# Decoder layer on eight cores: whole-unit score steps, mask on TensorE, host-transposed context, dummy matmuls in gaps, new orders

## The edit

- Tokens, context and output lie in DRAM as the core holds them, and the context arrives transposed: the transposes on TensorE and their copies are gone. The loads are shared by two queues and ordered anew; the query and key weights of ATT are second on the first queue.
- `relative` and `scores` run for a whole unit at a time (both halves), with one signal for the unit.
- For three of the eight `relative` halves the mask is added by TensorE (a bf16 identity times a bf16 mask, accumulated in PSUM), and ScalarE copies the result out; for the others VectorE adds it as before.
- The value matmuls write each head group to the rows where it is wanted, so four copies per attention become two. The XATT keys are masked straight from PSUM, in two halves, without the raw copy.
- Six of the eight XATT score halves are first copied out by ScalarE. Of the ATT subtractions four go to VectorE, of the XATT subtractions five to GpSimd. Two expert units run `up` and the GELU in two halves.
- 21 single matmuls of zeros (bf16, together 7,808 columns) stand between the real ones from the first norm to the XATT scores; nine, not ten, run ahead of the first transpose.
- The call lists of all engines, the PSUM banks and the choice of engine for small steps are new.

```diff
...
+COPIED = [(0, 0), (0, 1), (1, 0), (1, 1), (2, 1), (3, 1)]
+SPLIT = [2, 3]
...
+    x_in = dram_in("x", (128, NU, D))
+    ctx_in = dram_in("ctx", (D, NT))
...
+        def gelus(u, h):
+
+            return sum(2 if v in SPLIT else 1 for v in range(u)) + (h + 1 if u in SPLIT else 1)
...
             load_tokens(0)
+            load_weights(ATT, 0)
             load_weights(XATT, 0)
-            load_tokens(1)
-            load_down_weights()
-            load_weights(ATT, 0)
-            load_weights(XATT, 1)
+            load_weights(ATT, 1)
             load_up_weights()
-            load_weights(ATT, 1)
-            load_row()
             write_relative(0, 0)
             write_relative(0, 1)
             write_relative(1, 0)
-            write_relative(1, 1)
             read_relative(0, 0)
             read_relative(0, 1)
+            write_relative(1, 1)
+            read_relative(1, 0)
...
+            def sum_columns(a):
+                once(table_landed, 16)
+                pool.wait_ge(values_cleared[a], 1)
+                g.tensor_copy(V[a][:, :, :, 2 * HD:VW].rearrange("p b g z -> p (b g) z"),
+                              side.unsqueeze(1).broadcast_to([128, BC * NG, 2])).then_inc(values_cleared[a], 1)
...
+            def mask():
+                once(table_landed, 16)
+                A.copy(ident16[:, :], ident).then_inc(mask_made, 1)
+                A.copy(mask16[:, :], maskneg).then_inc(mask_made, 1)
...
+            def relative(u, h):
+                act.wait_ge(relative_done, u + 1)
+                A.copy(relst[:, u, h, 0:HALF].rearrange("p (c k) -> p c k", c=2),
+                       pair("relative", u, h)).then_inc(by_engine["relative",]["act"], 1)
...
+            load_table()
+            load_tokens(1)
+            load_context()
+            load_weights(XATT, 1)
+            load_row()
+            load_down_weights()
             prime(ACT.Exp)
-            load_table()
-            load_context(1)
...
+            def masked_keys(a, h, made):
+
+                return v.scalar_tensor_tensor(Km[a][:, :, h * NT // 2:(h + 1) * NT // 2],
+                                              made.unsqueeze(1).broadcast_to([128, NK, NT // 2]), bcol[:, a, 1:2],
+                                              kmask.unsqueeze(2).broadcast_to([128, NK, NT // 2]), ALU.add, ALU.mult)
+
+            def keys(h):
+                once(table_landed, 16)
+                dve.wait_ge(keys_done, h + 1)
+                masked_keys(ATT, h, ps[:, bank("keys", h), 0:NT // 2]).then_inc(by_engine["keys",]["dve"], 1)
+
+            def cross_keys(h):
+                once(table_landed, 16)
+                dve.wait_ge(cross_keys_done, h + 1)
+                masked_keys(XATT, h,
...
+                elif (u, h) in COPIED:
+                    scored = raw[:, u, h, :].rearrange("p (c k j) -> p c k j", c=2, j=S)
...
+            def warm(b, n, width=512):
 
                 take([b])
-                once(constants_made, 2)
+                once(constants_made, 1)
                 for k in range(n):
-                    m.matmul(ps[:, b, :], zeros[:, 0:128], zeros[:, :], start=True, stop=True)
...
-                for u in range(NU):
-                    last = m.matmul(ps[:, bank("values", a), tokens(u)], (xT, cxT)[a][:, tokens(u)], wv[a], start=True,
-                                    stop=True)
+                split = wv[a].rearrange("p (g z d) -> p g z d", z=2, d=HD)
+                for b in range(BC):
+                    for z in range(2):
+                        last = m.matmul(ps[64 * z:64 * z + 64, bank("values", a), b * S:(b + 1) * S],
+                                        (xT, cxT)[a][:, b * S:(b + 1) * S], split[:, :, z, :], start=True, stop=True)
                 last.then_inc(values_done[a], 1)
...
+            def relative(u):
+                for h in range(2):
+                    b = bank("relative", u, h)
+                    take([b, b + 1], at(("relative",), 2 * u + h))
                 once(relative_keys_made, 1)
                 once(*at(("queries", ATT), u))
-                for r in (2 * h, 2 * h + 1):
-                    last = m.matmul(ps[:, b + r % 2, 0:NK * S], Q[32 * r:32 * r + 32, tokens(u)],
-                                    relw[32 * r:32 * r + 32, :, :], start=True, stop=True)
+                masked = [PLACE["relative",][2 * u + h] == "act" for h in range(2)]
+                for h in range(2):
+                    if masked[h]:
+                        once(mask_made, 2)
+                        for c in range(2):
+                            m.matmul(ps[:, bank("relative", u, h) + c, 0:NK * S], ident16[:, :],
+                                     mask16[:, :].unsqueeze(1).broadcast_to([128, NK, S]), start=True, stop=False)
+                for r in range(NK):
+                    last = m.matmul(ps[:, bank("relative", u, r // 2) + r % 2, 0:NK * S], Q[32 * r:32 * r + 32, tokens(u)],
+                                    relw[32 * r:32 * r + 32, :, :], start=not masked[r // 2], stop=True)
                 last.then_inc(relative_done, 1)
 
-            def scores(a, u, h):
...
+            def scores(a, u):
+                for h in range(2):
+                    b = bank("scores", a, u, h)
+                    if a == ATT:
+                        take([b, b + 1], (relative_added, 2 * u + h + 1))
+                    elif (u, h) in COPIED:
                         take([b, b + 1], (scores_copied, COPIED.index((u, h)) + 1))
                     else:
                         take([b, b + 1], at(("subtract", a), 2 * u + h))
-                    for k in range(NK):
-                        once(*at(("cross_keys",), k))
+                if a == ATT:
+                    once(*at(("keys",), u // 2))
+                else:
+                    once(*at(("cross_keys",), u // 2))
                 once(*at(("queries", a), u))
-                for r in (2 * h, 2 * h + 1):
+                for r in range(NK):
+                    b = bank("scores", a, u, r // 2)
                     for par in range(2):
                         c = (2 * u + par) * S
                         last = m.matmul(ps[64 * par:64 * par + 64, b + r % 2, 0:NK * S], Q[32 * r:32 * r + 32, c:c + S],
...
-                once(centred_moved, 1)
+            def up(u, h=None):
+                once(*at(("centred",), 0))
                 once(*at(("norm_T", FFN), u))
-                m.matmul(whole("up", u), xT[:, tokens(u)], w1c[:, :], start=True, stop=True).then_inc(up_done, 1)
+                if h is None:
+                    take([bank("up", u)], (gelu_done, gelus(u, 1)))
+                    m.matmul(whole("up", u), xT[:, tokens(u)], w1c[:, :], start=True, stop=True).then_inc(up_done, 1)
+                else:
+                    take([bank("up", u, h)], (gelu_done, gelus(u, h)))
+                    m.matmul(ps[:, bank("up", u, h), 0:256], xT[:, tokens(u)], w1c[:, h * 256:(h + 1) * 256],
+                             start=True, stop=True).then_inc(up_done, 1)
 
...
-            warm(7, 10)
+            warm(1, 9)
             norm_T(ATT, 0)
-            centred_gate()
+            warm(1, 1)
+            warm(1, 1, 192)
             norm_T(ATT, 1)
             queries(ATT, 0)
+            warm(2, 1, 448)
             queries(ATT, 1)
-            keys(0)
-            relative(0, 0)
-            relative(0, 1)
-            relative(1, 0)
-            relative(1, 1)
-            scores(ATT, 0, 0)
-            scores(ATT, 0, 1)
+            warm(2, 1, 320)
+            relative(0)
+            relative(1)
             norm_T(ATT, 2)
             norm_T(ATT, 3)
-            context_T(0)
-            context_T(1)
+            keys(0)
+            cross_keys(0)
             queries(ATT, 2)
+            values(XATT)
+            relative(2)
+            queries(ATT, 3)
+            relative(3)
+            warm(2, 1)
+            warm(2, 1, 128)
+            scores(ATT, 0)
+            scores(ATT, 1)
             keys(1)
-            queries(ATT, 3)
-            values(XATT)
             values(ATT)
             centred()
-            cross_keys()
-            relative(2, 0)
-            relative(2, 1)
-            relative(3, 0)
-            relative(3, 1)
-            scores(ATT, 1, 0)
-            scores(ATT, 1, 1)
-            scores(ATT, 2, 0)
             scores_T(ATT, 0, 0)
             scores_T(ATT, 0, 1)
-            scores(ATT, 2, 1)
+            cross_keys(1)
+            warm(5, 1, 384)
             attend(ATT, 0, 0)
             attend(ATT, 0, 1)
-            scores(ATT, 3, 0)
+            scores(ATT, 2)
             scores_T(ATT, 1, 0)
+            warm(1, 1, 256)
             outputs_T(ATT, 0)
+            warm(1, 1)
+            warm(1, 1, 320)
+            scores_T(ATT, 1, 1)
             project(ATT, 0)
             attend(ATT, 1, 0)
-            scores_T(ATT, 1, 1)
+            warm(4, 1, 320)
             attend(ATT, 1, 1)
+            scores(ATT, 3)
+            scores_T(ATT, 2, 0)
```

(102 more changed lines are left out.)

604 lines of the change are left out of this document (290 added, 314 removed).

## The computation

```python
def attn(x, Wq, bq, Wk, bk, Wv, bv, Wo, bo, rel_key):
    q, k, v = (split_heads(x @ W + b) for W, b in ((Wq, bq), (Wk, bk), (Wv, bv)))
    scores = einsum('bhid,bhjd->bhij', q, k)
    rel = einsum('bhid,pd->bhip', q, rel_key)
    bias = take_along_axis(rel, clip(j - i + p - 1, 0, p - 1), axis=3)
    logits = where(j <= i, (scores + bias) * hd ** -0.5, -inf)
    return merge(softmax(logits) @ v) @ Wo + bo

def xattn(q, k, v, Wq, bq, Wk, bk, Wv, bv, Wo, bo):
    Q, K, V = split_heads(q @ Wq.T + bq), split_heads(k @ Wk.T + bk), split_heads(v @ Wv.T + bv)
    return merge(softmax(einsum('bhqd,bhkd->bhqk', Q, K)) @ V) @ Wo.T + bo

def ffn(x, Wg, bg, W1, W2):              # 8 experts of rank 64, best 2
    gates, idx = top_k(x @ Wg.T + bg, 2)
    h = gelu(einsum('nd,erd->enr', x, W1))
    eout = 2.0 * einsum('enr,edr->ned', h, W2)
    return sum(softmax(gates) * take(eout, idx))

x = x + attn(layernorm(x))
x = x + xattn(layernorm(x), ctx, ctx)
x = x + ffn(layernorm(x))
```

## The kernel as it stood

| what | value |
|---|---|
| time, median of 3 runs | 87.84 us (87.58 to 88.28) |
| time of the profiled execution | 87.62 us |
| its span on the slowest core (core 0) | 86.0 us |
| spans of the 8 cores | 83.5 to 86.0 us |
| busy TensorE matmul | 72.0 us (84%) |
| busy VectorE | 54.9 us (64%) |
| busy ScalarE, GpSimd | 29.2 us, 27.1 us |
| chain that ended last | TensorE 58%, VectorE 15%, issue 9%, DMA 8% |
| mean granted TensorE clock of the cores | 0.777 to 0.841 |

### One profiled run, no edit

One profiled execution on the slowest core, in us unless ns is written; L12 is line 12 of the kernel. 1 busy time (PEld: TensorE's weight loads), 2 busy tenths in 40 slices (PEclk: granted clock), 3 DMA queues, 4 the chain that ended last, 5 costly groups with the idle time before them and its releaser, 6 DMA issues.

```text
span 86.0 us, 2636 instructions; the slowest of 8 cores (83.5 to 86.0 us)
## 1 busy us (share of the span) xinstructions
PE 72.0 (84%) x892; PEld 46.2 (54%) x892; DVE 54.9 (64%) x167; ACT 29.2 (34%) x64; POOL 27.1 (31%) x50
## 2 busy tenths in 40 slices
PE   1982599999954999979679999999779889989990
PEld 0312464499622544547343476775466676547770
DVE  3746247420879998213296983559998989797541
ACT  2400146045940005020210222561444269785400
POOL 4047243000030436300304934212220205796600
PEclk9999999999999555555555555699999999999999
DMA  0969500979205768850000000000000000000112
GB/s 0 228 136 283 200 15 0 360 200 114 75 8 159 224 241 248 216 148 7 0 0 0 0 8 4 11 0 0 11 0 0 8 0 8 0 0 4 30 30 61
DMA packets 5644, 6.53 MB, mean 76 GB/s; under 512 B 640, under 2 KB 3456, under 8 KB 5632
## 3 DMA queue, kind: packets, MB, share of 16 engines
q1 hardware_dynamic: 4944, 5.97, 24.2%
q10 hardware_dynamic: 688, 0.41, 2.4%
HBM read 3.95 MB, written 2.42 MB: 74 GB/s over the span
## 4 chain that ended last, share of the span: by engine, by line
PE 58%; DVE 15%; issue 9%; DMA 8%; POOL 3%; SPq 2%; POOLq 1%; ACT 1%; DVEq 1%; ACTq 0%
PE ps L1116 11%; PE ps L1107 9%; DMA wall<-W 8%; PE ps L1131 8%; PE ps L1086 5%; PE ps L1077 4%; PE ps L1145 4%; DVE negm L732 3%; PE ps L1046 3%; PE ps L1175 2%; PE ps L1034 2%; PE ps L1140 2%; PE ps L1070 2%; DVE relst L709 2%; DVE SS L740 2%
## 5 line engine op out<-in xcount | busy, mean ns | idle before, releaser
L540 ACT ACTIVATE PT<-ps 128x512 f32<-128x512 f32 x16 | 9.6, 597 | 27.2 <-PE ps L1116 27.1
L1116 PE MATMUL ps<-tab,SS 128*128 128x128 f32 x64 | 13.9, 356 | 1.8 <-DVE SS L740 1.5
L1116 PEld LDWEIGHTS ps<-tab,SS 128*128 128x128 f32 x64 | 9.2, 179 | 6.1 <-issue 6.0
L382 POOL TENSOR_TENSOR rstd<-mv,nhalf 128x1 f32<-128x1 f32 x12 | 6.7, 558 | 18.1 <-DVE mv L656 17.9
L1107 PE MATMUL ps<-Km,Q 32*64 32x256 f32 x128 | 11.7, 557 | 0.2 <-ACT Q L530 0.2
L407 POOL TENSOR_TENSOR SS<-SS,negm 128x512 f32<-128x512 f32 x8 | 8.3, 1042 | 10.9 <-DVE negm L732 10.8
L1131 PEld LDWEIGHTS ps<-V,PT 128*32 128x32 f32 x512 | 7.0, 133 | 5.3 <-issue 5.3
L1131 PE MATMUL ps<-V,PT 128*32 128x18 f32 x512 | 8.3, 204 | 1.0 <-ACT PT L540 0.8
L1086 PE MATMUL ps<-relw,Q 32*128 32x256 f32 x32 | 6.5, 593 | 2.3 <-DVE relst L709 2.2
L709 DVE TENSOR_TENSOR relst<-ps,tab 128x512 f32<-128x512 f32 x8 | 5.2, 684 | 2.4 <-PE ps L1086 2.4
L1086 PEld LDWEIGHTS ps<-relw,Q 32*128 32x128 f32 x32 | 3.2, 264 | 5.6 <-issue 5.4
(11 more groups left out here) (83 smaller groups left out, 114.2 us busy)
## 6 DMA issues: line engine op xcount, KB each, us to landing
rel_scratch<-relst SPq DMA_DIRECT2D x8, 264.0 KB, 2.7
relsh<-rel_scratch SPq DMA_DIRECT2D x16, 128.0 KB, 3.5
wall<-W SPq DMA_DIRECT2D x4, 128.0 KB, 6.8
w<-W SPq DMA_DIRECT2D x2, 256.0 KB, 7.1
cx<-ctx ACTq DMA_DIRECT2D x2, 128.0 KB, 4.6
X<-x SPq DMA_DIRECT2D x2, 128.0 KB, 4.0
out<-yst SPq DMA_DIRECT2D x4, 64.0 KB, 1.5
tab<-table ACTq DMA_DIRECT2D x1, 141.0 KB, 5.0
```

What stands on the lines that cost most here:

```text
L382: g.tensor_tensor(rstd[:, u:u + 1], mv[:, u, 1:2], nhalf[:, :], ALU.pow).then_inc(deviation_done[a], 1)
L540: A.activation(PT[a][:, u, h, :], whole("scores_T", a, u, h), ACT.Exp, scale=HD ** -0.5 if a == ATT else 1.0).then_inc(exponentials_done[a ...
L1116: last = m.transpose(ps[:, b, k * 128:(k + 1) * 128], SS[a][:, u, h, k * 128:(k + 1) * 128], ident)
```

## A guess before measuring

Bounds: loads then TensorE first, TensorE at half clock in the middle, VectorE from 60 us, TensorE at the end. The terms 1 + 1.8 + 3 = 5.8 us gave 82.0 us, range 77.5 to 86.5 us.

## Measured

Faster: a run takes 17.4% less time than it did.

The changed kernel took 72.34 us (median of 4 runs, 72.02 to 72.71) against 87.71 us (87.35 to 88.28) for the kernel before beside it. The ratio is 0.826, with a 95% interval of 0.819 to 0.834: 15.4 us faster. The profiled execution took 72.02 us, with spans of 67.2 to 70.5 us and mean granted clocks of 0.975 to 1.000 (before: 83.5 to 86.0 us and 0.777 to 0.841).

The account below looks back on a forecast made before the run.

Parts of the forecast that it names:

- The start, 1 us: At the kernel's start: with the query weights second in their queue the norm becomes the limit, about 1 us earlier.
- the transposes and key masking, 1.8 us: In the front: context transposes (0.85 us) and key masking on VectorE (0.99 us) leave the chain, together 1.8 us.
- I expect the dummies to hold the clock only for part of that stretch: From 30 to 50 us, TensorE at clock 0.50: full clock could shrink 20 us to about 15; 3 us counted.
- I count nothing there, nor in the expert layer: From 60 to 70 us and expert layer: five subtractions leave VectorE but return as slower GpSimd ones and ScalarE copies; nothing counted.
- The strongest case for slower: Clock falls anyway, dummies (about 6.7 us) mostly precede real work, half scores wait for whole units: about 90 us; slower 0.11.

## Afterwards

### Why the prediction was wrong

The prediction had the direction and missed the size: 5.8 us forecast, 15.4 us measured, below its range.

**The main cause of the outcome.** Two causes are the largest that the runs show, and each was undone alone in the changed kernel: the new order of the front (4.9 us lost without it) and the spread of the elementwise work of self-attention (ATT) over the engines (6.0 us lost). The gain lies in the two stretches where they act: the front, up to the first exponential, and the ATT stretch behind it, which the kernel before runs at half clock. Sixteen exponentials on ScalarE mark the way; the fifth is the first of unit 2 of ATT and the sixteenth the last of cross-attention (XATT). Means of the eight cores of the profiled executions, in us:

| kernel | to the 1st | 1st to 5th | 5th to 16th | 16th to the end |
|---|---|---|---|---|
| before | 31.4 | 16.1 | 21.2 | 15.8 |
| changed | 22.8 | 9.1 | 21.9 | 15.0 |
| changed, no dummies in gaps | 23.7 | 8.7 | 20.8 | 14.8 |
| changed, old front order | 27.3 | 9.8 | 21.4 | 15.0 |
| changed, old ATT split | 23.3 | 12.0 | 23.4 | 15.3 |
| changed, old XATT split | 23.0 | 9.0 | 29.1 | 14.7 |
| changed, both old splits | 23.5 | 12.0 | 29.6 | 15.1 |
| before, new loads | 29.2 | 16.1 | 21.3 | 16.1 |

8.6 us were gained up to the first exponential, 7.0 from there to the fifth, and 0.1 in all behind it.

In the front, the order is the largest piece that was measured. With the keys, values and centring put ahead of the relative steps of units 2 and 3 again, as in the kernel before, the changed kernel took 77.25 us, 4.9 us more, and its first exponential came 4.5 us later. The new loads alone, in the kernel before, brought it 2.2 us earlier. What the clock gave here is not parted from that: the mean of a core was 0.74 to 0.93 ahead of the first exponential before, and 0.93 to 1.00 in the changed kernel.

From the first to the fifth exponential, the spread of ATT's elementwise work over the engines is the largest piece that was measured. With the mask on VectorE for all halves and the ATT subtractions all on GpSimd, the changed kernel took 78.3 us, 6.0 us more, and this stretch 12.0 us. TensorE waited 2.8 us for a norm that stood in GpSimd's list behind a late subtraction. The step from 16.1 to 12.0 us is not parted further: the orders, the whole-unit steps, the PSUM banks and the clock changed together there.

The spread of XATT's work is needed by the new orders, but is no gain of its own over the kernel before. With ScalarE's copies left out and all XATT subtractions on VectorE the changed kernel took 79.4 us, 7.1 more, all of it between the fifth and the sixteenth exponential; TensorE waited 3.2 us for a score bank that VectorE freed late. The kernel before has the same old split in lists laid out for it, and is through that stretch in 21.2 us. So the 84.0 us with both old splits back, 11.7 of the 15.4, say that split and orders hang together, and not that the split brought 11.7. These losses overlap (11.7 and 4.9 are more than 15.4) and are no shares of the gain. The value matmuls with fewer copies and the XATT keys masked from PSUM were not tried alone.

**The start, 1 us, and the transposes and key masking, 1.8 us.** This is one of the two steps that failed: 2.8 us were summed up for the front, and 8.6 came. The sum had no term for the order of the work ahead of the first exponential, which is worth 4.5 us there. The start itself was too small as well: on core 0 the first query matmul moved from 10.17 to 7.72 us, 2.4 and not 1 us, as the transpose of the first norm came earlier too (6.67 instead of 8.16 us). Yet put alone into the kernel before, the new loads and the host's transpose changed the time by a ratio of 0.995 only. The lead grew on the way: the first write of relative scores came 2.6 us earlier (11.70 instead of 14.32 us on core 0), and VectorE's first use of what was read back 8.1 us (19.35 instead of 27.46 us).

**"I expect the dummies to hold the clock only for part of that stretch", 3 us.** This is the other step that failed. From the first to the fifth exponential the clock went from 0.50 to 1.00 on all eight cores, and 7.0 us were gained, but the dummies (the matmuls of zeros between the real ones) did not bring them: without them the changed kernel took 72.02 us and this stretch 8.7. The step took VectorE's waits as given. In the kernel before VectorE was busy there for 8.4 of 16.1 us, in the changed one for 7.3 to 8.2 us of 8.2 to 10.6. How much of the 7.0 us went through the clock stays open. In the kernel before with 30 dummies added, four cores had 0.83 to 0.84 there and still took 15.2 to 15.4 us, the dummies' own time included, which made 2.8 to 3.3 us on the cores that stood at 0.50 to 0.52. Over a whole span the clock was worth more: in one execution of that kernel cores at 1.000 spanned 77.0 and 77.6 us and one at 0.842 spanned 86.4, and in its profiled execution the first exponential came at 28.9 us on average instead of 31.4. So it was right that half clock costs many microseconds, and wrong that the dummies were the remedy. That closed gaps are what kept the clock fits the runs and is not shown by itself: with both old splits put back and all dummies in place the clock of the cores fell to 0.855 to 0.978.

The Trainium skill, "TensorE: Matmul & The Clock Gate", Part 1, says that throttled is the default state and that activity releases it, between 1.2 and 2.4 GHz. The traces agree on the two states and on the fall: whole windows stand at 0.50 or 1.00, and core 0 of the kernel before fell to 0.50 at 28 us, after three microseconds in which TensorE was busy for 0.27, 0.43 and 0.31 us. They agree less on the release: from 30 to 50 us TensorE was busy for 17.75 us there and the clock stayed at 0.50.

**"I count nothing there, nor in the expert layer".** As a net this was right: the stretch from the fifth to the sixteenth exponential became 0.7 us longer and the end 0.8 us shorter. The working behind it was in part luck. Of the five XATT subtractions that leave VectorE only two ran between 60 and 70 us in the kernel before; three started at 50.05, 54.34 and 59.47 us. And the prices, which were right (GpSimd 1042 ns, ScalarE's copy 589 ns), do not tell what the split does: put back, VectorE's busy time grew by 2.0 us for both parts and the kernel's time by 11.7. What changed was waiting.

**The strongest case for slower** had the dummies stand before real work. With the front order put back this seems to happen: the kernel took 77.25 us with them and 75.29 without (1.5 us apart by the ratios, with intervals that overlap). In the new order they fell into gaps.

### What to carry to other kernels

Price a moved instruction by what its engine's list and its buffer hold up, and not by its duration: inside orders laid out without it, 2.0 us of VectorE work put back cost 11.7 us. Where an engine waits 3 us for a bank or a small operand, look for the one instruction ahead of it in the releaser's list, and for an idle engine that can empty the bank.

Before the loss from undoing a piece is credited to that piece as gain, compare the same stretch with the kernel before: XATT's split cost 7.1 us to undo, in a stretch that was no slower in the kernel before (21.2 us against 21.9 in the changed one).

Do not count on dummies for a low TensorE clock. In the changed kernel, leaving them out changed nothing (72.02 against 72.34 us); in the kernel before, added ones raised the clock of most cores and the time stayed at 88.92 against 87.45 us.

### What was not expected of the hardware

The clock differs from core to core and from run to run with the same program: 0.842 to 1.000 within one execution of the kernel before with dummies, and since the slowest of eight cores counts, better clocks on most of them brought nothing (88.92 us). In the changed kernel without the dummies the clock matters little: cores at 0.901 and 1.000 spanned 68.9 and 67.8 us in one execution.

A low clock also outlasts the gap that it follows. In the kernel before, TensorE was busy for 9.22 of 10 us from 30 to 40 us and still stood at 0.50, up to 55 us; all eight cores stood at 0.50 from 32 to 48 us.
